# Row-score products issued last in each key step of a fused attention and expert kernel

## The diff under test

In each key step PE used to issue the row-score products right behind the scores. Now it issues them behind everything else that belongs to the attention in that step: the turned maximum, the turned outputs, the projections, and the values products. The sub-key scores, the image jobs and `ups` still come after them. Nothing changes on the other engines, and the order of the row products among themselves and in the bank ring is the same.

```diff
@@ -1681,8 +1681,6 @@
                                 last = pe.matmul(SCORES[n % 2][:, k * Q:(k + 1) * Q], kst[:, h, t * P:(t + 1) * P], qst[:, h, :],
                                                  start=True, stop=True)
                             last.then_inc(x_ready, 1)
-                            for chunk in row_chunks(h, p, ahead):
-                                row_chunk(*chunk)
                             if h < H - 1 or ahead:
                                 nn, nh = (g, h + 1) if h < H - 1 else (g + 1, 0)
                                 if p == MAX_AT + 2:
@@ -1717,6 +1715,8 @@
                                     weigh(g - 1, H - 1, WCH - 2 + p)
                             elif p % 2:
                                 weigh(g, h, (p - 3) // 2)
+                            for chunk in row_chunks(h, p, ahead):
+                                row_chunk(*chunk)
                         if sel and h == 1 and p == 2:
 
                             pe.wait_ge(x2_ready, g)
```

## What the kernel has to compute

```python
h = tok(x, conv_w, conv_b, lin_w, lin_b)          # (4, 3136, 128)
h = concatenate([h, txt], axis=1)                 # (4, 3264, 128)
# attention, 8 heads of 16
scores = einsum('bhqe,bhke->bhqk', Q, K) / sqrt(16)
out = einsum('bhqk,bhke->bhqe', softmax(scores), V)
h = h + concat(out) @ Wo + bo
# experts: 8 heads, top 8 of 128 + 128 sub-keys, top 8 of their 64 sums
x = einsum('nd,nhkd->nhk', q_tok, w_down_embed[indices])
vals = gelu(x) * softmax(best_s)
h = h + einsum('nhk,nhkd->nd', vals, w_up_embed[indices])
```

## The kernel as it stood

| | |
|---|---|
| time, median of 3 | 9037.77 us (9024.75 to 9042.33) |
| the profiled execution: time, span | 9029.68 us, 9027.4 us |
| PE busy | 7736.8 us, 86% |
| DVE busy | 7662.2 us, 85% |
| POOL busy | 6400.9 us, 71% |
| ACT busy | 5493.8 us, 61% |
| granted TensorE clock, mean | 0.94 |

### Profiler output for the unedited kernel

One profiled execution on the slowest core, in us unless ns is written; L12 is line 12 of the kernel. 1 busy time (PEld: TensorE's weight loads), 2 busy tenths in 40 slices (PEclk: granted clock), 3 DMA queues, 4 the chain that ended last, 5 costly groups with the idle time before them and its releaser, 6 DMA issues.

```text
span 9027.4 us, 202150 instructions
## 1 busy us (share of the span) xinstructions
PE 7736.8 (86%) x47971; PEld 3282.6 (36%) x47971; DVE 7662.2 (85%) x36497; ACT 5493.8 (61%) x13569; POOL 6400.9 (71%) x6660
## 2 busy tenths in 40 slices
PE   6888888888888889888788888888988888888873
PEld 3343333333333333333333333333433333333331
DVE  5888888888888888888788888888888888888873
ACT  2556666666566666666566666666666666666652
POOL 0367777777677777777767777777777777777777
PEclk8999999999999999999899999999999999999986
DMA  4243443445433433434633434433463333333332
GB/s 98 58 116 111 115 119 112 117 115 129 121 102 113 118 113 113 117 113 114 144 93 111 118 113 114 118 112 114 121 137 94 112 111 113 111 112 112 111 106 82
DMA packets 579094, 1009.39 MB, mean 112 GB/s; under 512 B 240313, under 2 KB 359036, under 8 KB 577660
## 3 DMA queue, kind: packets, MB, share of 16 engines
q0 software_dynamic: 315392, 856.06, 33.6%
q1 hardware_dynamic: 262396, 138.57, 6.2%
HBM read 948.35 MB, written 45.71 MB: 110 GB/s over the span
## 4 chain that ended last, share of the span: by engine, by line
PE 33%; DVE 29%; POOL 19%; issue 16%; SPq 1%; ACT 1%; DVEq 1%; DMA 1%; ACTq 0%; POOLq 0%
POOL gathered L786 19%; DVE mxp L1150 8%; PE bank L1530 7%; PE bank L1651 7%; PE bank L1681 5%; PE bank L1555 5%; DVE gathered L1086 4%; DVE shared L1282 3%; PE bank L1573 2%; DVE xd L1086 2%; PE bank L1609 2%; DVE shared L1277 2%; DVE p L1301 1%; DVE oneh L1318 1%; DVE picked L1320 1%
## 5 line engine op out<-in xcount | busy, mean ns | idle before, releaser
L786 POOL DMA_INDIRECT gathered<-in_table,idx x6656 | 6400.7, 962 | 2611.4 <-issue 2043.2
L914 ACT ACTIVATE probs<-bank 128x512 f32<-128x512 f32 x5408 | 3158.3, 592 | 2455.7 <-PE bank L1681 2348.1
L1150 DVE TENSOR_REDUCE mxp<-bank 128x1 f32<-128x512 f32 (+1 forms) x5824 | 3470.5, 636 | 523.2 <-PE bank L1555 448.8
L1555 PE MATMUL bank<-key_stack,query_stack 96*128 96x512 bf16 (+1 forms) x5824 | 2068.9, 375 | 922.4 <-DVE mxp L1150 810.8
L882 ACT ACTIVATE gathered<-gathered,gv 128x128 f32<-128x128 f32 x6656 | 2352.0, 392 | 175.6 <-DVE gv L1132 158.8
L1681 PE MATMUL bank<-query_stack,key_stack 128*128 128x256 bf16 x10816 | 2113.2, 281 | 73.7 <-issue 62.3
L1530 PE MATMUL bank<-gathered,idf 128*128 128x512 f32 x3328 | 1954.5, 673 | 178.8 <-ACT gathered L882 167.0
L1086 DVE CUSTOM_DVE_ANT_0 gathered<-x2c,gathered 128x128 f32<-128x128 f32 x6656 | 1820.5, 281 | 250.2 <-DMA gathered<-in_table,idx 244.7
L1651 PE MATMUL bank<-probs,values 128*32 128x256 f32 x21632 | 1921.1, 404 | 0.1
L1681 PEld LDWEIGHTS bank<-query_stack,key_stack 128*128 128x128 bf16 x10816 | 877.1, 102 | 1991.2 <-issue 1623.6
L1555 PEld LDWEIGHTS bank<-key_stack,query_stack 96*128 96x128 bf16 x5824 | 578.2, 99 | 1308.7 <-DVE mxp L1150 1084.6
(11 more groups left out here) (158 smaller groups left out, 4509.4 us busy)
## 6 DMA issues: line engine op xcount, KB each, us to landing
gathered<-in_table,idx POOLq DMA_INDIRECT x6656
piece_slab<-in_x SPq DMA_DIRECT2D x36, 560.0 KB, 4.2
query_stack<-q_parts SPq DMA_DIRECT2D x1248, 16.0 KB
key_stack<-key_cols SPq DMA_DIRECT2D x144, 84.0 KB
q_parts<-qparts SPq DMA_DIRECT2D x52, 192.0 KB
key_cols<-piece_parts SPq DMA_DIRECT2D x42, 168.0 KB
hres<-h_rows SPq DMA_DIRECT2D x52, 128.0 KB
out_rows<-ostage SPq DMA_DIRECT2D x104, 64.0 KB
```

The lines of the kernel that those rows point to most:

```text
L786: pool.indirect_dma_start(gat[0:rows, (j % RING) * PAIR + k, :], None, table, bass.IndirectOffsetOnAxis(ap=idx[a][0:rows, col:col + 1], ax ...
L914: act.activation(probs[:, n % 4, :], SCORES[n % 2][:, :], ACT.Exp, scale=E ** -0.5)\
L1150: dve.tensor_reduce(mxp[:, a, c:c + 1], ROWS[turn][:, 0:CW[c]], AX_X, ALU.max).then_inc(r_free, 1)
L1555: pe.matmul(ROWS[turn][:, 0:CW[c]], qst[0:SROWS, head, a * P:(a + 1) * P], kst[0:SROWS, head, c * CH:c * CH + CW[c]], start=True, stop=Tru ...
```

## Expected

The prediction took PE and DVE to hold each other where the change acts. It set 65 us won under PE's waits against some 50 us lost in DVE's, -15 us in sum, giving 9022 us, range 8940 to 9110.

## Timing with the edit

About level: a run takes 0.34% more time than it did.

| | before | after |
|---|---|---|
| median of 6 runs | 9033.38 us (9024.75 to 9042.33) | 9066.57 us (9063.49 to 9077.82) |
| ratio | | 1.0034, 95% interval 1.0023 to 1.0044 |
| profiled execution: time, span | 9029.68, 9027.4 us | 9068.06, 9065.9 us |
| PE / DVE busy | 7736.8 / 7662.2 us | 7724.1 / 7692.7 us |
| granted TensorE clock, mean | 0.94 | 0.935 |

A forecast was written before the change was run, and what follows sets the result against it.

The forecast's parts named there:

- What bounds the stretch: Where the change acts, PE (86% busy) and DVE (85%) hold each other; a row-score product needs the bank freed three chunks back.
- The values products in front of the row products, in seven of thirteen steps: Values products run under PE's wait for reductions: 65 us won, some 50 us lost as DVE waits longer, net -15 us.
- a third of the 180 us at most: DVE's waits for row products: six in ten grow by 0.6 us, 180 us at most; a third counted, some 50 us lost.
- 650 of 1.2 us: PE's 810.8 us idle before row products taken as about 650 waits for reductions, 1.2 us in the mean.
- The waits of what else is passed: Turned maxima, outputs and projections, which wait for DVE and ACT, ahead of row products: named as a risk, absent from the sum.
- the strongest way to the other side: Row products behind turned maxima, outputs, projections: DVE lacks a full bank once or twice per query tile, 1 to 1.5 us each; 9100 us.
- Room at POOL: POOL waits only 63.9 + 20.1 us for DVE and PE in 3000 us, 2.8%, leaving at most some 240 us to gain.
- Range: Whole kernel: 8940 to 9110 us around 9022; faster by over 0.2% 0.42, within 0.2% 0.25, slower by over 0.2% 0.33.

## Review

### Why the prediction was wrong

The main cause: the change put the row products behind waits that are not theirs. In three steps of each tile PE's program waits for DVE or ACT (to turn the finished heads, to project them, to project the next queries), and the row product that DVE needed to keep on reducing now stood behind that wait and its matmuls. Adding just these three waits in front of the row products, with every matmul in its old place, made the kernel 0.26% slower (9063.51 against 9041.13 us); reordering those three steps of 104 alone made it 0.27% slower; the whole change 0.34%. With the waits alone, 51 idle stretches of PE at the query projection, 0.40 us each, sum to 20.5 us against a cost of 22 us; no run adds that one wait alone.

- *What bounds the stretch.* It was said that PE and DVE hold each other through three banks, and that neither has much slack. Right: 3 waits in 104 steps, of 1.0 us at the most in the typical case, showed in the total.
- *The values products in front of the row products, in seven of thirteen steps.* The forecast was 65 us of PE work won, 50 us of DVE time lost, net -15 us. With the row products last only where nothing but values products is passed, the kernel took 9013.8 against 9038.88 us, -25 us (ratio 0.9976, 0.9966 to 0.9986). The sign was right. The way there is not shown: PE's wait for reductions at the row products fell by only 7 us in that run (810.8 to 804.2), where 65 us were forecast, while DVE's wait for the sub-key scores, which come later in PE's order, fell by 97 us (165.5 to 68.9). Nor do the terms hold when worked again: a third of the 180 us at most is 60 and not 50, which leaves -5 us, and the trace has 554 waits of PE's matmuls of 1.5 us in the mean, not 650 of 1.2 us (the other 778 of the 1332 are waits of weight loads).
- *The waits of what else is passed.* The step that failed. The sum stopped at the values products and put the turned outputs, turned heads and projections that the row products also pass at nothing. Their mechanism was named, as the strongest way to the other side, with 1 to 1.5 us once or twice a tile and 9100 us, but no term of the sum held it. It was the term that decided the side: with the row products last only in the steps that have such work, the kernel took 9072.29 against 9038.88 us, ratio 1.0041 (1.0028 to 1.0053). Its size was about half of what was said: 33 us over 51 tiles are 0.65 us a tile. The diff showed it, since these blocks all stand between the old and the new place and each begins with a wait. The waits of before did not: PE's waits for a normalized head sum to 2.7 us over the whole run (2.1 for the turned heads, 0.6 for the projection), because PE was still at work on the row products when DVE finished the head. At the steps with these two waits 3 of the 208 row products waited themselves; at the query projection none did, and in the tile at 3998 us they ended 0.17 us after the normalizing. A wait that the profile gives as small may be covered by the work ahead of it, and shows in full once that work is moved behind it.
- *The two parts together.* With values in front as well, PE waits longer for the normalizing at the query projection: 50.7 us over 51 tiles after the change, 24.3 us with only the steps with turned or projected work reordered. So the two parts need not add. Their ratios give +0.17%, the whole +0.34%; the intervals overlap.
- *The granted clock.* It does not explain the loss. It was 0.936 to 0.940 in the runs of the kernel before that stand beside the waits-alone runs, and 0.936 to 0.940 with the waits alone, which are slower; 0.941 to 0.943 in the slowest kernel (9072.29 us) and 0.929 to 0.933 in the fastest (9013.8 us).
- *Room at POOL.* Up to 240 us of room was forecast. It did not limit the 25 us won in the part that won, and does not bear on the loss, in which POOL's waits for indices grew from 539.2 to 583.5 us.
- *Range.* 9066.57 us lies in the 9022 forecast's range of 8940 to 9110; the side was wrong.

The Trainium skill, "TensorE: Matmul & The Clock Gate", section "Step-by-step: what each phase is for", says that weight loads may be pulled ahead but that "The MATMULs themselves stay in program order". The traces agree: after the change the row products of head 1 step 6, whose bank was free, start at 4019.72, behind a projection that waited 1.02 us.

Open: how the cost divides between the three places (reordering the projection's step alone cost 0.23%, 0.13 to 0.32; the other two steps alone 0.12%, 0.02 to 0.21, with matmuls and hardly a new wait of PE in front of the row product), and what exactly the values products' part wins.

### What to carry to other kernels

When an instruction is moved behind others on an in-order engine, list the waits of everything that it passes, not only their durations; the diff has them and the profile before does not, if each is covered by the work that is about to move behind it. Move a producer behind work that is ready when the engine gets there (here the values products, before which PE idled 0.1 us in all; -0.24%), and keep it ahead of anything that waits for the engine it feeds. If a move touches many kinds of steps, try it by kind: here one edit held a win of 0.24% and a loss of 0.41%.

### What was not expected

One row of DVE's waits did not rank the costs, and DVE's idle time in all nearly did. Idle in all is the span less the busy time of each page; every row is one profiled execution, compared with that of the kernel before (span 9027.4, busy 7662.2, idle 1365.2 us). Executions of one kernel differ by some 10 to 20 us, so small differences between rows mean nothing.

| row products last | DVE's wait for row products | DVE idle in all | span |
|---|---|---|---|
| only behind values products | +75.1 us | -36.7 us | -17.9 us |
| only in steps with turned or projected work | +104.7 | +43.3 | +44.5 |
| only in three steps | +118.8 | +37.5 | +36.7 |
| only head 1 step 6 | +19.8 | +19.7 | +21.9 |
| only head 0 steps 6 and 7 | +72.4 | +21.8 | +21.6 |
| nowhere, only the three waits moved | +14.3 | +21.8 | +28.7 |
| everywhere (the change) | +214.1 | +8.0 | +38.5 |

The wait that a change enlarges can be given back at others: after the whole change DVE's wait before the sub-key maxima fell from 165.5 to 73.1 us. Where nearly all values products stayed behind the row products, the idle time in all grew by nearly as much as the span, so there the loss is mostly time in which DVE stands still. Where they were moved in front, busy time grew too (18.8 us in the faster kernel, 30.5 us after the whole change), 21.6 and 21.3 us of it in the same number of reductions, which overlap less in the records; there neither figure alone gives the time.
